# A new order of the four engine queues in an attention and feed-forward stack

**Profiler page.** The page is one execution under the profiler, slowest core; times in us unless marked ns, Lnnn a source line. Parts: engine busy times, 40 slices in busy tenths (PEclk is TensorE's granted clock), DMA queues, the critical chain, the costliest instruction groups (busy, mean ns, idle before and its releaser), DMA issues.

```text
span 2297.8 us, 57397 instructions
## 1 busy us (share of the span) xinstructions
PE 1904.6 (83%) x21280; PEld 1479.8 (64%) x21376; DVE 1897.9 (83%) x3113; ACT 1671.3 (73%) x3063; POOL 1047.6 (46%) x700
## 2 busy tenths in 40 slices
PE   5898867888798888789887988987898888889883
PEld 3455436776676677577766767775776766677662
DVE  6777749998798989788898888887899888988863
ACT  4666647877687877678786777877777877878770
POOL 3533214554455445545446444445454454444431
PEclk7899978999899999899998999998999999999996
DMA  2000010101101111111111111110111120110110
GB/s 71 2 3 1 29 36 27 34 26 38 49 28 39 33 39 41 34 39 34 35 30 50 34 30 41 32 48 25 48 30 30 30 59 25 39 41 21 36 34 23
DMA packets 56454, 77.30 MB, mean 34 GB/s; under 512 B 30184, under 2 KB 38440, under 8 KB 56360
## 3 DMA queue, kind: packets, MB, share of 16 engines
q1 hardware_dynamic: 56360, 76.26, 11.4%
HBM read 20.47 MB, written 2.10 MB: 10 GB/s over the span
## 4 chain that ended last, share of the span: by engine, by line
PE 38%; DVE 27%; issue 17%; ACT 13%; SPq 2%; DVEq 1%; DMA 1%; POOL 1%; ACTq 0%; POOLq 0%
PE ffn_ps L1590 8%; DVE ssq_pair L835 5%; ACT q_diag L1189 4%; DVE turned L876 4%; DVE turned L870 3%; DVE rowmax L890 3%; PE ffn_ps L1623 3%; PE proj_ps L1513 3%; PE score_ps L1574 3%; PE turn_ps L1529 3%; PE proj_ps L1515 2%; PE proj_ps L1514 2%; PE turn_ps L1556 2%; DVE gelu L922 2%; ACT unit L1147 2%
## 5 line engine op out<-in xcount | busy, mean ns | idle before, releaser
L553 POOL TENSOR_TENSOR unit<-unit,table 128x1024 f32<-128x1024 f32 x192 | 457.8, 2385 | 909.9 <-DVE turned L870 664.9
L876 DVE TENSOR_TENSOR turned<-turned,unit 128x1024 f32<-128x1024 f32 x192 | 348.4, 1815 | 2.2 <-POOL unit L553 2.1
L1513 PE MATMUL proj_ps<-wqkv_hi,shift_lo 128*128 128x512 f32 x576 | 280.9, 488 | 82.8 <-DVE shift_lo L820 40.5
L559 POOL TENSOR_TENSOR probs<-probs,rrow 128x512 f32<-128x512 f32 x192 | 332.1, 1750 | 19.6 <-DVE rrow L906 19.6
L1147 ACT ACTIVATE unit<-proj_ps 128x512 f32<-128x512 f32 x384 | 220.7, 598 | 143.6 <-PE proj_ps L1515 136.4
L885 DVE TENSOR_TENSOR ready<-turned,rnorm 128x1024 f32<-128x1024 f32 x192 | 291.3, 1517 | 36.6 <-PE turn_ps L1529 31.5
L1205 ACT ACTIVATE probsT<-turn_ps 64x512 f32<-64x512 f32 x384 | 227.1, 591 | 42.3 <-PE turn_ps L1539 37.2
L1529 PE MATMUL turn_ps<-ident,ready 128*128 128x128 f32 x1536 | 218.8, 281 | 46.9 <-ACT q_diag L1189 29.0
L1529 PEld LDWEIGHTS turn_ps<-ident,ready 128*128 128x128 f32 x1536 | 183.6, 144 | 92.2 <-issue 29.0
L870 DVE TENSOR_TENSOR turned<-unit,table 128x1024 f32<-128x1024 f32 x192 | 238.8, 1244 | 0.7
L835 DVE TENSOR_REDUCE ssq_pair<-squares 128x16 f32<-128x1024 f32 x192 | 224.8, 1211 | 17.6 <-ACT squares L1154 17.6
(11 more groups left out here) (150 smaller groups left out, 4017.9 us busy)
## 6 DMA issues: line engine op xcount, KB each, us to landing
v_odd<-v_even SPq DMA_DIRECT2D x96, 384.0 KB, 3.5
v_odd<-v_even SPq DMA_DIRECT2D x72, 128.0 KB, 3.4
gelu<-in_wqkv SPq DMA_DIRECT2D x14, 256.0 KB, 3.3
wo_s<-in_wo SPq DMA_DIRECT2D x6, 512.0 KB, 3.2
gelu<-in_wqkv SPq DMA_DIRECT2D x6, 512.0 KB, 3.7
f_shift<-xmid SPq DMA_DIRECT2D x24, 128.0 KB
f_shift<-xmid SPq DMA_DIRECT2D x24, 127.0 KB
w_s<-in_w SPq DMA_DIRECT2D x6, 384.0 KB, 4.0
```

The source lines that it names most:

```text
L553: pool.tensor_tensor(qk_rows(s, j), qk_rows(s, j), heads(row, H), ALU.mult).then_inc(own_out, 1)
L559: pool.tensor_tensor(probs[:, j], probs[:, j], each(rrow[:, j], 2 * WIN), ALU.mult).then_inc(probs_out, 1)
L876: dve.tensor_tensor(turned[:, j], turned[:, j], qk_rows(s, j), ALU.add).then_inc(rope_out, 1)
L1513: pe.matmul(there, shift_lo[:, tile], high, start=True, stop=False)
```

**Timings so far.**

- median of 3 runs: 2296.2 us (2290.9 to 2296.32)
- the profiled execution's own time: 2299.63 us
- its span in the profile: 2297.8 us
- mean granted TensorE clock: 0.926 of full speed
- busy, share of the span: PE 83%, DVE 83%, ACT 73%, POOL 46%
- chain that ended last, by engine: PE 38%, DVE 27%, issue 17%, ACT 13%, SP's queue 2%, POOL 1%

**Reference program.**

```python
x = x + layernorm(attn(layernorm(x)))          # x: (4, 512, 128), causal attention, 16 heads of 8
y = x = layernorm(x)                           # input of the stack
for i in range(6):                             # DEPTH
    # attention: 16 heads of 64, window 32, keys of the own and the previous window
    q, k, v = split(shift_tokens(y) @ Wqkv[i]) # (512, 128) @ (128, 3072) per sequence
    q = rotary(l2norm(q) * q_scale[i]) * scale
    k = rotary(l2norm(k) * k_scale[i]) / scale
    y = softmax_window(8 * q @ k.T) @ v @ Wo[i] + y
    # feed-forward, inner width 341
    a, gate = split(layernorm(shift_tokens(y), ln_g[i], ln_b[i]) @ W1[i] + b1[i])
    y = (a * gelu(gate)) @ W2[i] + b2[i] + y
out = x + layernorm(y)
```

**Patch.** All four `sequence` functions are written in another order. The helpers now take one half (`j`), one PSUM bank (`e`) or one tile (`t`) for each call, so that halves of different groups alternate. The query rows of the next group (`turn_rows(g + 1, 0, ...)`, `take_q(g + 1, ...)`) and the first half of its keys now close a group's part of the PE and ACT queues, and the first projections of group g + 3 stand there too. On DVE, `rope_sum_rows` and `scaled` act on group g + 2 rather than g + 1, `rotated` and `norms` on g + 3 rather than g + 2, and `top` of g + 1 closes the group. POOL divides the probabilities of group g - 1 in the pass in which it formerly divided those of g, and multiplies the own rows of g + 1 rather than g + 2. The Wo and W2 products are issued one tile at a time between attention steps. The copy of a sequence's rows into `xcur` becomes a DMA, where POOL copied them. b2 becomes row 341 of W2, which was zero, against a hidden value of 1 made by the bias columns (1/64 times gelu(64)); so POOL's addition of b2 to `xmid` is gone, and `ffn_store` adds `xmid` itself.

```diff
@@ -40,6 +40,7 @@
...
+ONE_GATE = 64.0
...
@@ -378,7 +378,6 @@
                 sp.dma_start(w1_s[:], w1[bass.ds(l, 1)].rearrange("o p c n -> p (o c) n")).then_inc(ffn_in, 16)
                 sp.dma_start(w2_s[:], w2[bass.ds(l, 1)].rearrange("o p c n -> p (o c) n")).then_inc(ffn_in, 16)
                 sp.dma_start(columns_s[:], columns[bass.ds(l, 1)].rearrange("o p n -> p (o n)")).then_inc(ffn_in, 16)
-                sp.dma_start(b2_s[:], b2[bass.ds(l, 1)].rearrange("o p n -> p (o n)")).then_inc(ffn_in, 16)
...
@@ -388,6 +387,17 @@
                 sp.dma_start(f_shift[1:P, :, half:], xmid[0:P - 1, :, half:]).then_inc(f_shift_in, 16)
                 sp.dma_start(f_shift[0:1, 1:, half:], xmid[P - 1:P, 0:NT - 1, half:]).then_inc(f_shift_in, 16)
+            def copy_rows(it, first, second):
+                if first:
+                    sp.wait_ge(b_normed, BATCH * NT)
+                elif second:
+                    sp.wait_ge(xT_ps, it)
+                else:
+                    sp.wait_ge(f_nT_ps, it - 2)
+                    sp.wait_ge(ffn_stored, it - 2)
+                sp.dma_start(xcur[:], XB[:, bass.ds((it & 3) * NT, NT), :]).then_inc(x_copied, 16)
...
@@ -401,6 +411,9 @@
                             load_qkv(l + 1, c)
                     if t == 3 and not (first and k < NT):
                         shift_rows(l * BATCH + k // NT - 1)
+                    if t == 1 and not (last and k > tiles - NT):
+                        copy_rows(l * BATCH + k // NT + 1, first and k < NT, first and k < 2 * NT)
...
@@ -531,14 +544,11 @@
             with pool.Fori(1, BATCH - 1) as b:
                 sequence_a(b)
             sequence_a(BATCH - 1, last=True)
-            def copy_rows(it):
-                pool.tensor_copy(xcur[:], XB[:, bass.ds((it & 3) * NT, NT), :]).then_inc(x_copied, 1)
...
@@ -552,39 +562,32 @@
                 row = table[:, bass.ds(it // BATCH, 1), 2 * j, s, :].rearrange("p o d -> p (o d)")
                 pool.tensor_tensor(qk_rows(s, j), qk_rows(s, j), heads(row, H), ALU.mult).then_inc(own_out, 1)
-            def divide(g):
-                for j in range(2):
-                    pool.wait_ge(recip_out, 2 * g + j + 1)
-                    pool.tensor_tensor(probs[:, j], probs[:, j], each(rrow[:, j], 2 * WIN), ALU.mult).then_inc(probs_out, 1)
-            def add_b2(f):
-                pool.wait_ge(xmid_out, f + 1)
-                pool.wait_ge(ffn_in, ((f >> 2) + 1) * 16 * N_FFN)
-                pool.tensor_tensor(xmid_b2[:], xmid[:], b2_s[:].unsqueeze(1).broadcast_to([P, NT, D]), ALU.add).then_inc(b2_out, 1)
+            def divide(g, j):
+                pool.wait_ge(recip_out, 2 * g + j + 1)
+                pool.tensor_tensor(probs[:, j], probs[:, j], each(rrow[:, j], 2 * WIN), ALU.mult).then_inc(probs_out, 1)
             def sequence(it, first=False, last=False, next_layer=None):
                 for s in range(NT):
                     g = it * NT + s
                     ahead2 = not (last and s >= NT - 2)
                     nit2, ns2 = it + (s + 2) // NT, (s + 2) % NT
-                    if ahead2:
-                        own_rows(nit2, ns2, 0)
-                    if s == 0 and not last:
-                        copy_rows(it + 1)
-                    if s == 1 and next_layer is not None:
-                        for c in range(3):
-                            low_weights(next_layer, c)
+                    if not (first and s == 0) and not (last and s >= NT - 1):
+                        own_rows(it + (s + 1) // NT, (s + 1) % NT, 0)
                     if s == 2 and next_layer is not None:
+                        low_weights(next_layer, 0)
+                    if not (first and s == 0) and not (last and s >= NT - 1):
+                        own_rows(it + (s + 1) // NT, (s + 1) % NT, 1)
+                    if s == 2 and next_layer is not None:
+                        low_weights(next_layer, 1)
+                    if not (first and s == 0):
+                        divide(g - 1, 0)
+                        divide(g - 1, 1)
+                    if s == 2 and not first:
+                        inverse_root(f_eps, it, f_rstd)
+                    if s == 2 and next_layer is not None:
+                        low_weights(next_layer, 2)
                         low_weights(next_layer, 3)
-                    if ahead2:
-                        own_rows(nit2, ns2, 1)
-                    divide(g)
-                    if s == 1 and not first:
-                        inverse_root(f_eps, it, f_rstd)
-                    if s == 2 and not first:
-                        add_b2(it - 1)
             pool.wait_ge(b_normed, BATCH * NT)
...
@@ -924,9 +928,8 @@
             def ffn_store(f):
                 dve.wait_ge(w2_ps, f + 1)
-                dve.wait_ge(b2_out, f + 1)
                 dve.tensor_tensor(XB[:, bass.ds((f & 3) * NT, NT), :], ffn_ps[:, 0, :].rearrange("p (t d) -> p t d", t=NT),
-                                  xmid_b2[:], ALU.add).then_inc(ffn_stored, 1)
+                                  xmid[:], ALU.add).then_inc(ffn_stored, 1)
...
@@ -938,46 +941,52 @@
                     g = it * NT + s
                     ahead, ahead2 = not (last and s == NT - 1), not (last and s >= NT - 2)
                     nit2, ns2 = it + (s + 2) // NT, (s + 2) % NT
-                    if ahead:
-                        for j in range(2):
-                            rope_sum_rows(g + 1, (s + 1) % NT, j)
-                            scaled(g + 1, (s + 1) % NT, j)
-                    if s == 2 and not first:
-                        ffn_normed(f)
+                    if s == 1 and not last:
+                        low_rows(it + 1)
                     if ahead2:
-                        rotated(nit2, ns2, 0)
-                        for j in range(2):
-                            norms(g + 2, s, j)
                         root_floor(g + 2, s)
-                    if not first:
-                        if s == 1:
-                            residual(f)
-                        if s == 3:
-                            ffn_product(f, 0)
-                    for j in range(2):
-                        top(g, j)
-                    for j in range(2):
-                        below_top(g, j)
+                    below_top(g, 1)
+                    if s == 1 and not first:
+                        residual(f)
+                    row_sum(g, 0)
+                    row_inverse(g, 0)
+                    if not (last and s >= NT - 2):
+                        rope_sum_rows(g + 2, (s + 2) % NT, 0)
                     if ahead2:
                         root_residue(g + 2, s)
-                    if s == 1 and not last:
-                        low_rows(it + 1)
+                    row_sum(g, 1)
+                    row_inverse(g, 1)
+                    if not (last and s >= NT - 2):
+                        rope_sum_rows(g + 2, (s + 2) % NT, 1)
+                    if s == 2 and not first:
+                        ffn_product(f, 0)
+                    if ahead2:
+                        root_product(g + 2, s)
                     if s == 3 and not first:
+                        ffn_store(f)
+                    if s == 1 and not first:
+                        ffn_stats(f)
+                    if not (last and s >= NT - 2):
+                        scaled(g + 2, (s + 2) % NT, 0)
+                        scaled(g + 2, (s + 2) % NT, 1)
+                    if s == 1 and not first:
+                        ffn_normed(f)
+                    if not (last and s >= NT - 3):
+                        rotated(it + (s + 3) // NT, (s + 3) % NT, 0)
+                        rotated(it + (s + 3) // NT, (s + 3) % NT, 1)
+                    if not (last and s == NT - 1):
+                        top(g + 1, 0)
+                    if not (last and s >= NT - 3):
+                        norms(g + 3, (s + 1) % NT, 0)
+                    if not (last and s == NT - 1):
+                        below_top(g + 1, 0)
+                    if not (last and s >= NT - 3):
+                        norms(g + 3, (s + 1) % NT, 1)
+                    if s == 2 and not first:
+                        ffn_product(f, 2)
                         ffn_product(f, 1)
-                        ffn_product(f, 2)
-                    if ahead2:
-                        rotated(nit2, ns2, 1)
-                        root_product(g + 2, s)
-                    for j in range(2):
-                        row_sum(g, j)
-                    for j in range(2):
-                        row_inverse(g, j)
-                    if not first:
-                        if s == 1:
-                            ffn_stats(f)
-                        if s == 3:
-                            ffn_store(f)
+                    if not (last and s == NT - 1):
+                        top(g + 1, 1)
             dve.wait_ge(tables_out, N_TABLES)
...
@@ -1234,58 +1249,87 @@
                 for s in range(NT):
                     g = it * NT + s
```

(189 more changed lines are left out.)

279 lines of the change are left out of this document (102 added, 177 removed).

**Outcome.** Change in run time: -3.3%.

The new kernel took 2217.06 us (median of 4 runs, 2212.24 to 2225.63) against 2294.93 us for the kernel before (2290.9 to 2296.32). The ratio is 0.9668, 95% interval 0.9631 to 0.9704: faster by 77.9 us, or 3.3%.

A forecast was written before the change was run, and what follows sets the result against it. It took DVE and PE together, waiting in turn, as the bound. Gains of 4 + 1 + 1 less 2.5 give 3.5 us per sequence, 84 us over 24, about 76 after edge losses: 2220 us, range 2125 to 2305.

The forecast's parts named there:

- The change removes almost no work from DVE and PE, so what can be gained is DVE's idle time: DVE and PE, busy 302.16 and 302.94 of 350 us, each stand still about 12 us per sequence; DVE's idle time is gainable.
- 350 us hold four sequences, of 87.5 us each: Basis for turning profile waits into us per sequence: 350 us taken as four sequences of 87.5 us.
- The wait for the scores, 4 us per sequence, will go: Row maxima's wait on DVE, 20.3 us in 400, or 4.4 per sequence; most should go, counted as 4 us.
- The wait ahead of the scaled rows will halve, 1 us per sequence: Scaled rows' wait for PE's turning, 2 us per sequence; scaling a group later removes half, counted as 1 us.
- Tiles of attention fill the stretch in which DVE normalises, 1 us: PE has only 12.94 of 17 us of work while DVE normalises; attention tiles fill it, perhaps 1 us more.
- The statistics will wait 1.5 us longer per sequence: Wait ahead of layer-norm statistics, 3.2 us per sequence, grows 1.5 us because they stand closer behind the residual.
- The way to the other side: All 72 long additions at 1816 ns and statistics stalling 3 us more give 2346 us at worst; slower had chance 0.18.

**Why the time fell, and where the prediction held.**

**The main cause.** Most of the gain comes from the order in which the two halves of the 16 heads follow one another on TensorE, ScalarE and VectorE. DVE now does the subtraction of the first half between two norms and its row maximum ahead of them, and PE scores the first half before it turns the second half of the probabilities. The subtraction of the first half then ends 1.75 us before ScalarE takes up its exponential (mean over the groups, from the timelines). With the halves back in blocks on DVE (each step for both halves before the next step) it ended only 0.08 us before, ScalarE waited 146.7 us for it instead of 55.1, and PE waited 81.4 us instead of 30.4 for the heads that stand behind it in ScalarE's queue. With the halves in blocks on DVE alone the kernel took 2299.5 us (0.11% above the kernel before, with an interval from -0.03 to +0.25%); on PE and ScalarE alone, 2268.5 us; on all three, 2276.4 us. That is a loss of 82, 51 and 59 us, against a gain of 78 us. The parts do not add up, which fits orders that have to match; part of the 82 us may be the clock, which was granted at 0.921 there against 0.938. A further 23 us come from the new places of the split of the next layer's weights: with that at its old places the kernel took 2240.0 us, and TensorE waited 22.5 us again for the low parts (31.0 us before; the trace of the new kernel lists no such wait). The single tiles of Wo and W2 carry nothing: put together, 2219.9 us.

**What stays open.** These parts do not explain each piece of the gain. The time from the fourth group of a sequence to the first of the next went from 18.91 to 17.18 us, about 41 us in all. It stayed at 17.08 us with all halves in blocks, 17.29 with those of PE and ScalarE, and 16.91 with the weights' split at its old places; only with DVE alone in blocks did it rise, to 17.85. Against it stand the 2.2 us per sequence that were lost where the statistics wait. Four parts of the change were not undone by themselves: the rows prepared one group further ahead, the low parts of the shifted rows made earlier (TensorE's wait for them, 40.5 us before, is no longer listed), the copy by DMA, and b2 folded into W2.

**The forecast of 2220 us, faster, against 2217.06 us.** The number and the direction held. Most terms of the sum behind it did not:

- *The change removes almost no work from DVE and PE, so what can be gained is DVE's idle time.* This step failed. DVE's busy time fell by 157.5 us, as its additions and scalings stopped running into GpSimd's multiplications (1815 to 1216 ns, and 1517 to 1280 ns), while its idle time rose by 78.6 us. But this is not where the gain came from either: with the additions put behind GpSimd again they took 1662 ns, DVE was busy 80 us more, and the time was 2220.2 us. With GpSimd's multiplications cut to a sixteenth and an eighth in the old order, the time fell by 22 us only. DVE was as busy as PE, but its busy time alone did not set the pace: with GpSimd's work cut, its wait for PE's turns rose from 31.5 to 151.1 us.
- *350 us hold four sequences, of 87.5 us each.* Misread: a sequence took 77.0 to 78.5 us, and 86.5 to 87.1 us at a change of layers, 79.7 in the mean. Waits turned into us per sequence by it are 10% too long: 4.0 and 2.9 where the prediction has 4.4 and 3.2.
- *The wait for the scores, 4 us per sequence, will go.* It fell from 94.7 to 14.0 us, 3.4 per sequence. Right in size. What removes it is that PE's scores and DVE's row maxima match: with PE and ScalarE in blocks it came back to 111.8 us, with DVE in blocks as well it was 11.3 us. In that last run the time was still 59 us longer, so this wait cannot be counted as gained time by itself.
- *The wait ahead of the scaled rows will halve, 1 us per sequence.* It rose, from 31.5 to 86.3 us, or by 2.3 us per sequence. This step failed. The scalings for two groups ahead now wait until PE has turned the rows before them out of the same buffer.
- *Tiles of attention fill the stretch in which DVE normalises, 1 us.* Missed. In a stretch of 17 us there TensorE was busy 12.94 us before and 11.44 after, and over the run its wait for the normalised rows went from 55.0 to 62.3 us, that for the query rows on ScalarE from 29.0 to 73.3. What fell are the waits of the feed-forward part behind it. TensorE's waits at the gate, linear and W2 products (for the normed rows, gelu and the hidden rows) fell from 80.5 to 11.2 us, 2.9 us per sequence; its wait for the low part of the shifted rows, 40.5 us before, is no longer listed in the trace. What these waits alone were worth was not run.
- *The statistics will wait 1.5 us longer per sequence.* Mis-sized: 78.6 to 145.7 us, 2.8 us per sequence. The issue of the third transfer of the shifted rows takes 6.5 us (median) on the sync queue in both kernels, and less work on DVE now stands between the residual and the statistics.
- *The split of the weights* had no term at all, though its 31 us of waiting stood in the trace. It was worth 23 us.
- *The way to the other side:* if all additions and scalings took 1816 ns and the statistics stalled 3 us more, 2346 us. The stall came nearly as large as that (2.8 us), the slower additions did not; with additions of 1662 ns the time rose by 3 us only.

So the total was met by terms that missed in both directions, and its closeness to 2217 us is luck. The mechanism that the forecast names, less waiting ahead of the row maxima and the scaled rows, is only in part what the runs show.

**Collisions of DVE and GpSimd.** In the traces, whichever of the two begins first goes through. An addition that began 0.16 us ahead of a division took 1.17 to 1.20 us and the division 1.91 to 1.95; one that began while GpSimd was at work took 2.06 to 2.25 us, and a division that met no addition took 1.05. The Trainium skill says on its page "SBUF — State Buffer", section "SBUF: two separate sides", that DVE and GpSimd share a pair of ports as an exclusive lock, that the one that starts first has it for the whole instruction, and that a DVE operation with two SBUF inputs is among those that contend, against a GpSimd operation that reads SBUF. The trace agrees: the first one runs undisturbed, and the division grew by 0.86 to 0.90 us, of about 1.0 us that the addition still had to run. The mean of 1494 ns, with the additions behind, hides this: about half of those divisions took 1.05 us and the others 1.9.

**What to carry to other kernels.**

An engine with much busy time need not be the one to relieve: here 167 us less of it, in the old order, brought 22 us. In a loop where four in-order queues feed one another, look at which half-step the next engine waits for, and move that one ahead on all engines at once; with one engine out of step the whole gain was lost (2299.5 us). Once-per-layer work such as a weight split deserves its own term, as its waits are few and long.

**What the hardware showed that was not expected.**

- A head start of 0.16 us decides which of two engines pays for a collision: a division that begins that much behind an addition takes 1.9 us instead of 1.05, and the addition its 1.2. With about half of the additions paying instead, the time changed by 3 us.
- With the statistics and the normalising placed later, the kernel took 2281.7 us, 64 above the new one, although DVE waited 81 us less for the shifted rows. Four 128x128 normalising instructions took 1321 ns each behind GpSimd's 5.34 us pair, and 389 ns otherwise, and TensorE's wait for their result rose from 62.3 to 132.0 us.
- The transfer of 0.8 KB of shifted rows holds the sync queue for 6.46 us at its issue, where its two neighbours, of 128 and 127 KB, take 0.68 and 0.76 us.
- The mean granted clock rose only from 0.926 to 0.938, and the gate matmuls went from 760 to 626 ns each. No run tells how much of the gain is due to the clock, but it is not the main part: with GpSimd's multiplications cut in both orders the granted clock was alike (0.936 to 0.938 and 0.937 to 0.941) and 61.5 us still lay between them, and with PE and ScalarE in blocks it was 0.942 in a kernel 51 us slower.
